# A graph attention kernel: each group's last chunk of rows fetched by SyncE transfers with register offsets instead of a GpSimd gather

**Trace summary.** The page is one execution under the profiler, slowest core; times in us unless marked ns, Lnnn a source line. Parts: engine busy times, 40 slices in busy tenths (PEclk is TensorE's granted clock), DMA queues, the critical chain, the costliest instruction groups (busy, mean ns, idle before and its releaser), DMA issues. The chain is left out here.

```text
span 5497.0 us, 102617 instructions
## 1 busy us (share of the span) xinstructions
PE 3011.6 (55%) x23513; PEld 2363.7 (43%) x23525; DVE 4065.0 (74%) x14407; ACT 1348.8 (25%) x4964; POOL 3357.5 (61%) x3535
## 2 busy tenths in 40 slices
PE   4331114565666666666665676665665666566562
PEld 1221013454544444455554445444444544444451
DVE  9999996677676777777676657767777676777777
ACT  3442222221212122121212432121211212121125
POOL 0000007777777777777777267777777777777770
PEclk9655556777777777777777667777776777777675
DMA  3000003222222222222222522222222222222223
GB/s 66 0 0 0 0 4 89 55 55 53 52 55 55 55 55 51 55 54 55 55 55 51 99 62 55 55 55 55 55 55 54 52 55 55 55 54 55 53 49 71
DMA packets 260902, 276.45 MB, mean 50 GB/s; under 512 B 166869, under 2 KB 175285, under 8 KB 260526
## 3 DMA queue, kind: packets, MB, share of 16 engines
q0 software_dynamic: 112640, 115.57, 10.8%
q1 hardware_dynamic: 147886, 157.55, 9.8%
HBM read 256.78 MB, written 16.09 MB: 50 GB/s over the span
## 5 line engine op out<-in xcount | busy, mean ns | idle before, releaser
L769 POOL DMA_INDIRECT G<-rows,ixs x3456 | 3281.7, 950 | 1072.1 <-issue 1023.2
L939 DVE SCALAR_TENSOR_TENSOR acc<-acc,aS,psY 65x128 f32 x3520 | 1206.4, 343 | 817.1 <-PE psY L833 557.9
L784 PE MATMUL psX<-PT,oht 128*128 x3532 | 946.6, 268 | 1182.8 <-DVE logit L898 1042.1
L833 PE MATMUL psY<-G,wr 128*65 128x128 f32 x7040 | 1287.4, 314 | 182.5 <-DVE acc L939 163.3
L898 DVE CUSTOM_DVE_ANT_0 junk<-psX,G 128x192 f32<-128x192 f32 x3520 | 1157.3, 346 | 221.9 <-DMA G<-rows,ixs 178.7
L784 PEld LDWEIGHTS psX<-PT,oht 128*128 128x128 bf16 x3532 | 410.4, 116 | 1476.5 <-issue 1462.3
L833 PEld LDWEIGHTS psY<-G,wr 128*65 128x65 f32 x7040 | 896.5, 163 | 272.9 <-issue 237.1
L787 PE MATMUL psX<-v2lo,oht 128*128 128x128 bf16 x3532 | 958.4, 271 | 0.0
L786 PE MATMUL psX<-v,oht 128*128 128x128 bf16 x3532 | 956.5, 271 | 0.0
L785 PE MATMUL psX<-PTlo,oht 128*128 x3532 | 934.7, 265 | 0.1
L862 ACT ACTIVATE wr<-G,wS 128x64 f32<-128x64 f32 x3520 | 862.9, 334 | 0.0
(11 more groups left out here) (176 smaller groups left out, 2281.2 us busy)
## 6 DMA issues: line engine op xcount, KB each, us to landing
tb<-types_lin SPq DMA_DIRECT2D x222, 512.0 KB
G<-rows,ixs POOLq DMA_INDIRECT x3520, 2.4
G<-rows SPq DMA_DIRECT2D x28, 224.0 KB, 4.7
res<-rows SPq DMA_DIRECT2D x28, 224.0 KB, 4.8
mt<-marks_d SPq DMA_DIRECT2D x110, 48.1 KB
rows<-G SPq DMA_DIRECT2D x2, 1568.0 KB, 12.4
rows<-G SPq DMA_DIRECT2D x14, 224.0 KB, 3.6
rows<-res SPq DMA_DIRECT2D x14, 224.0 KB, 4.3
```

The costliest lines, as they stand in the source:

```text
L769: nc.gpsimd.indirect_dma_start(G[:, p, u, L:L + D], None, tab[hop], bass.IndirectOffsetOnAxis(ap=ixs[:, p, u:u + 1], axis=0)).then_inc(gat ...
L784: nc.tensor.matmul(x[:, 0:L], piece, PT[:, bass.ds(first, L)], start=True, stop=False)
L833: nc.tensor.matmul(psY[:, v % 8, :], wr[:, v // 16, v % 16, :], G[:, pq, v, 0:L], start=True, stop=True).then_inc(y_ok, 1)
L939: nc.vector.scalar_tensor_tensor(spot, spot, aS[:, pq, v:v + 1], psY[:, v % 8, :], ALU.mult, ALU.add).then_inc(acc_ok, 1)
```

**Starting point.**

| What | Before |
|---|---|
| Timed runs (2) | 5499.69 and 5500.91 us, median 5500.3 us |
| Profiled execution: span | 5497.0 us |
| GpSimd busy | 3357.5 us (61%) |
| VectorE busy | 4065.0 us (74%) |
| TensorE matmul busy | 3011.6 us (55%), mean granted clock 0.699 |
| ScalarE busy | 1348.8 us (25%) |
| DMA, mean over the span | 50 GB/s |

**Reference program.**

```python
def _hop(emb, head, tail, rel_e, W, N):
    a_input = jnp.concatenate([emb[head], emb[tail]], axis=-1)
    e = jax.nn.leaky_relu(jnp.sum(a_input @ W * rel_e, axis=-1), 0.2)
    seg_max = jax.ops.segment_max(e, head, num_segments=N)
    ex = jnp.exp(e - seg_max[head])
    denom = jax.ops.segment_sum(ex, head, num_segments=N)
    alpha = ex / denom[head]
    agg = jax.ops.segment_sum(emb[tail] * alpha[:, None], head, num_segments=N)
    return agg + emb
# x: (12500, 64) float32; src, dst, edge types: (212500,) int32; 64 edge types
for _ in range(2):
    emb = _hop(emb, head, tail, rel_e, W, N)
    emb = emb / jnp.maximum(jnp.linalg.norm(emb, axis=-1, keepdims=True), 1e-12)
    res = 0.5 * res + emb
out = _layernorm(x + res)
```

**Patch.** From a hop's second group on (groups 1 to 54), GpSimd leaves out the gather of chunk 31. SyncE loads the 128 byte offsets of that chunk's rows (`ri`), reads them into registers eight at a time and sends one transfer of 256 bytes for each row. The first 32 rows go when the buffer is free (`sc_ok`), the next 32 behind the second load of types, the last 64 behind the wait for `acc_ok`. VectorE waits for them (`rowg`) before the logit of chunk 31. The sort stage also writes the table of offsets (payload with the type bits cleared, times 4) to HBM in two stores.

```diff
...
+                for k in range(2):
+                    nc.vector.tensor_scalar(tailr[k].rearrange("p b c -> p (b c)"), typi[:, k * COLS // 2:(k + 1) * COLS // 2], -T, 2,
+                                            ALU.bitwise_and, ALU.logical_shift_left).then_inc(tail_ok, 1)
+                dve.wait_ge(tail_ok, 2)
...
+                def tails_of(g):
+                    return tails_lin[bass.ds((g * CG + CG - 1) * L, L)].rearrange("(a e) -> a e", a=1)
...
                 @block.sync
                 def _(sp):
...
+                    sp.dma_start(ri[0:1, 1, :], tails_of(1)).then_inc(ril, 16)
+
+                    flat = tab[hop].rearrange("n d -> (n d)").bitcast(u8)
+
+                    def rows(p, e0, e1):
+                        for e in range(e0, e1, 8):
+                            regs = [sp.alloc_register(f"tail{next(serial)}") for _ in range(8)]
+                            sp.reg_load(regs, ri[0:1, p, e:e + 8])
+                            for i, r in enumerate(regs):
+                                at = sp.snap(r, donate=True, min_val=0, max_val=N * ROW)
+                                sp.dma_start(G[e + i:e + i + 1, p, CG - 1, L:L + D].bitcast(u8), flat[bass.ds(at, ROW)].rearrange("(a d) -> a d", a=1)).then_inc(rowg[p][e // 32], 16)
 
                     def step(g, p, k, logits, sums):
                         if not logits:
                             return
+                        given = reached(g, 1)
                         if reached(g, 1):
                             sp.wait_ge(oht_ok, O0 + 4 * g)
                             sp.sem_inc(sp_turns, 1)
                         sp.dma_start(tb[:, 1, :], types_lin[bass.ds(g * 2 * HL + HL, HL)].partition_broadcast(2 * T)).then_inc(tbl[1], 16)
+                        if given:
+                            sp.wait_ge(ril, 16 * (hop * NGRP + g))
+                            sp.sem_inc(sp_turns, 1)
+                            if reached(g, 2):
+                                sp.wait_ge(sc_ok, C0 + CG * (g - 1))
+                                sp.sem_inc(sp_turns, 1)
+                            rows(p, 0, 32)
                         sp.wait_ge(oht_ok, O0 + 4 * g + 2)
                         sp.sem_inc(sp_turns, 1)
                         sp.dma_start(tb[:, 0, :], types_lin[bass.ds(g * 2 * HL + 2 * HL, HL)].partition_broadcast(2 * T)).then_inc(tbl[0], 16)
+                        if given:
+                            rows(p, 32, 64)
...
                         sp.dma_start(fd[0:1, p, :], first_ix[bass.ds(g, 1), :]).then_inc(fdl[p], 16)
+                        if given:
+                            sp.dma_start(ri[0:1, 1 - p, :], tails_of(g + 1)).then_inc(ril, 16)
+                            rows(p, 64, L)
                     steps(sp, step)
...
                         for u in range(CG):
...
+                            if u == CG - 1 and reached(g, 1):
+                                continue
...
-                                    dve.wait_ge(gath[p][j], 128 * (hop * USES[p] + k + 1))
+                                    if j < 3:
+                                        dve.wait_ge(gath[p][j], 128 * (hop * USES[p] + k + 1))
+                                    else:
+                                        dve.wait_ge(gath[p][j], 112 * (hop * USES[p] + k + 1) + (16 * (hop + 1) if p == 0 else 0))
+                                if u == CG - 1 and reached(g, 1):
+                                    for quarter in range(4):
+                                        dve.wait_ge(rowg[p][quarter], 512 * (hop * (USES[p] - (p == 0)) + k + p))
```

More of the change, by code:

```diff
@@ L7, in gnn_kernel @@
 def gnn_kernel(nc, x, src, dst, etype, rel, W, out):
-    f32, i32, bf16, u16 = mybir.dt.float32, mybir.dt.int32, mybir.dt.bfloat16, mybir.dt.uint16
+    f32, i32, bf16, u16, u8 = mybir.dt.float32, mybir.dt.int32, mybir.dt.bfloat16, mybir.dt.uint16, mybir.dt.uint8
     ALU, ACT, AX = mybir.AluOpType, mybir.ActivationFunctionType, mybir.AxisListType
@@ L27, in gnn_kernel @@
     RP, RC = 125, E // 125
+    ROW = 4 * D
+    assert T == D
     assert RP * RC == E and E + N <= L * COLS
@@ L42, in gnn_kernel @@
     marks_d = nc.dram_tensor("marks_d", [COLS, MW], f32, kind="Internal").ap()
+    tails_lin = nc.dram_tensor("tails_lin", [COLS * L], i32, kind="Internal").ap()
     firsts = nc.dram_tensor("firsts", [COLS], f32, kind="Internal").ap()
@@ L158, in gnn_kernel @@
             w_tr, w_ev, pt_tr, pt_ev, pt_mm, pt_out, pt_hi, pt_mid, prepb = (sem(n) for n in ("w_tr", "w_ev", "pt_tr", "pt_ev", "pt_mm", "pt_out", "pt_hi", "pt_mid", "prepb"))
-            marked, ends_ok, typ_ok, ends_out, ends_in, chain_ok, first_in, metaw = (sem(n) for n in (
-                "marked", "ends_ok", "typ_ok", "ends_out", "ends_in", "chain_ok", "first_in", "metaw"))
+            marked, ends_ok, typ_ok, tail_ok, ends_out, ends_in, chain_ok, first_in, metaw = (sem(n) for n in (
+                "marked", "ends_ok", "typ_ok", "tail_ok", "ends_out", "ends_in", "chain_ok", "first_in", "metaw"))
             k_rdy, v_rdy, k_tr, v_tr, k_ev, v_ev, held_ok = (sem(n) for n in ("k_rdy", "v_rdy", "k_tr", "v_tr", "k_ev", "v_ev", "held_ok"))
+            tailr = [t.bitcast(i32).rearrange("p (b c) -> p b c", c=L) for t in (held[:, :], swap[:, :, :].rearrange("p k n -> p (k n)"))]
             held_at = []
@@ L244, in _ @@
                 sp.dma_start(types_lin.rearrange("(b p e) -> p b e", p=L, e=L), typb[:, :, :]).then_inc(metaw, 16)
+                sp.wait_ge(tail_ok, 2)
+                for k in range(2):
+                    sp.dma_start(tails_lin[k * COLS * L // 2:(k + 1) * COLS * L // 2].rearrange("(b p e) -> p b e", p=L, e=L), tailr[k]).then_inc(metaw, 16)
                 sp.wait_ge(ends_ok, 1)
@@ L258, in _ @@
                 sp.dma_start(first_ix, chix[:, :]).then_inc(metaw, 16)
-                sp.wait_ge(metaw, 64)
+                sp.wait_ge(metaw, 96)
             @block.gpsimd
@@ L632, in gnn_kernel @@
         tbl = [sem(f"tbl{p}") for p in range(2)]
+        ril = sem("ril")
+        rowg = [[sem(f"rowg{p}{j}") for j in range(4)] for p in range(2)]
         lr_ok, cst, acc0, oht_ok, x_ok, lg_ok, lt_ok, az_ok, row_ok, d_ok, col_ok, ae_ok, ar_ok, w_ok, ws_ok, sc_ok, y_ok, acc_ok = (sem(n) for n in (
@@ L677, in gnn_kernel @@
                 fd = sb(s2, f"fd{hop}", [1, 2, CG], i32)
+                ri = sb(s2, f"ri{hop}", [1, 2, L], i32)
                 logit = sb(s2, f"logit{hop}", [L, 2, CG])
@@ L752, in step @@
                         sp.dma_start(fd[0:1, p, :], first_ix[bass.ds(g, 1), :]).then_inc(fdl[p], 16)
+                        if given:
+                            sp.dma_start(ri[0:1, 1 - p, :], tails_of(g + 1)).then_inc(ril, 16)
+                            rows(p, 64, L)
                     steps(sp, step)
+                    sp.wait_ge(ril, 16 * (hop + 1) * NGRP)
                 @block.gpsimd
```

**Effect.** Change in run time: +41.5%.

The changed kernel takes 7782.6 us (two runs, 7780.8 and 7784.5) where the kernel before takes 5500.3 us: 1.4155 times as long, 95% interval 1.4114 to 1.4196. The 2,282 us more are 21.1 us for each of the 108 changed groups.

What follows compares the result with a forecast made beforehand. SyncE was to replace GpSimd as the bound: 51 us of rows plus 7 us of other work, 58 us a group against 40.2, adds 1,920 us over 108 groups, to about 7,400 us; expected 7,300 us, range 6,200 to 8,700.

Steps and rivals of the forecast that it cites:

- GpSimd bounded the edge stages: Edge stages: GpSimd's 797 gathers at 1.255 us each, 40.2 us for a group's 32, set the period; VectorE waits for them.
- one gather of 32 was worth 135 us: GpSimd, 108 changed groups: one gather fewer saves 1.25 us a group, 135 us in all, the most the change can win.
- SyncE would become the bound: SyncE's queue: with 128 added transfers a group it needs about 58 us, against 40.2 us a group before.
- The price of sending one row: SyncE's queue: a row's transfer, with register address but no wait, costs 0.40 us; 128 of them 51 us a group.
- All the rest of SyncE's work: SyncE, each group: five old transfers, the index load and 16 register loads add 7 us, by estimate.
- The sum, 58 us a group: SyncE's period: 51 us of rows plus 7 us of other work; stages grow by 1,920 us to about 7,400 us.
- The time forecast, 7,300 us: Whole kernel: 7,300 us expected, range 6,200 to 8,700; slower by over 2% given a chance of 0.89.
- The case worked out for 0.32 us a row: SyncE's queue, cheaper rows: a period of about 47 us a group and 6,250 us in all.
- The reason given why nothing would hide it: Each group's end: the last 64 rows need the free buffer and VectorE needs them for the last chunk, so groups wait.
- The strongest way to the other side: SyncE: address work overlaps issue, 128 rows take 36 us, under 38.9 us; time 5,370 us; faster by over 2% given 0.07.
- The two stores and VectorE passes in the sort: Sort stage ahead of the edge stages: two added VectorE passes and two stores cost a few us.

**Why the prediction was right in direction and near in size, and which steps missed.**

The main cause: 128 transfers of one row each, with 16 register loads, fill SyncE's queue for 61.4 us a group, against the 40.2 us that 32 gathers took on GpSimd. VectorE can finish a group only when its rows have come (it waited 2,269 us for them), and GpSimd only then gets a free buffer. Inside the loop SyncE works through its list without a wait and sets the period. 108 x (61.4 - 40.2) = 2,290 us, and 2,282 us were measured. When SyncE sent only the last 64 of the 128 rows, and GpSimd gathered the other 64, the kernel took 5501.8 us, as before the change.

- That GpSimd bounded the edge stages, and that one gather of 32 was worth 135 us: right. With the gather left out and nothing in its place the kernel took 5370.9 us, 134 us less than the kernel before beside it (5505.2 us). This is all that the change could win, and it is 17 times smaller than what it cost.
- That SyncE would become the bound: right. Its waits inside the groups fell from 3,878 us to 17 us over the run.
- The price of sending one row, put at 0.40 us, between two prices read from neighbouring transfers in the trace (0.32 us with fixed addresses, 0.48 us with addresses worked out in a loop): too high. With the register loads taken out, 64 rows took 20.89 us, 0.326 us each, 41.7 us a group and not 51. The register offset shows in the trace as one MOVE of 29 ns ahead of the transfer; the longer gap in the loop held a wait, a semaphore instruction and more arithmetic, and none of these belongs to a row. The lower of the two prices was the right one.
- All the rest of SyncE's work, put at 7 us: too low, and this is the term that was missed. With the registers loaded once a hop the kernel took 6348.0 us, so 16 loads a group cost 13.3 us, 0.83 us each. The old transfers (six a group in the trace, not the five that were counted, as the types go in two halves), the load of offsets and the loop take the remaining 61.4 - 41.7 - 13.3 = 6.4 us. The loads stood in this lump without a price, though the trace of the kernel before had one: a load of eight registers took VectorE 597 ns in the median, and a load of two or six took TensorE 812 ns. Sixteen of them at these prices are 9.6 to 13.0 us, more than the whole lump.

```profile
L932 DVEq TENSOR_LOAD <-fd x440: 590/597/847, 893.6 to 5388.6; - x147
L778 PEldq TENSOR_LOAD <-fp x882: 534/812/1014, 862.2 to 5359.7; - x177
```

- The sum, 58 us a group: the two misses, 9 us too much and about 13 us too little, nearly cancelled, and the period was 61.4 us. The time forecast, 7,300 us (the sum itself gave 7,400 us), lay 6% under the 7,783 us measured and the range held it; that it came so near is luck. With the row at its true price and the lump left at 7 us, the same sum would have given 41.7 + 7 = 48.7 us a group and about 6,420 us. The case worked out for 0.32 us a row has a slip as well: 128 x 0.32 + 7 is 48 us, not 47, and the time about 6,340 us, not 6,250.
- The reason given why nothing would hide it, that the last 64 rows can only be sent when the buffer is free and VectorE needs them: wrong. SyncE's list of waits in the changed kernel has no wait for a free buffer. With just these late 64 rows sent by SyncE there was no loss (5501.8 us). With all 128 sent into a tile that nobody reads and VectorE waiting for none of them, the kernel still took 7747.0 us, and VectorE waited 2,484.5 us for the loads of types behind them. It is the length of the queue that costs, not the lateness of the rows.
- The strongest way to the other side, 0.28 us a row with 128 rows at 36 us and so under 38.9 us: it left out the 7 us that the prediction itself gave to the rest. With them it is 43 us, over 38.9, and the time about 5,800 us, so by the prediction's own terms even this case was no gain. The trace shows why it didn't come either. The transfer alone holds the queue for 228 ns, MOVE and the gaps around it bring a row to 0.326 us, and the loads come on top.

The Trainium skill, page "DMA: Bandwidth & Descriptors", section "Issuing engines are not separate DMA queues", says that the time to initiate a transfer on a sequencer "is usually small relative to the DMA itself". For a single row the trace agrees: its issue held the queue for 0.23 us, and VectorE went on 1.4 us after the last issue began. But rows went out every 0.42 us (64 in 27.11 us), so that their landings overlap, while the issues of one queue add up: 128 times 0.326 us are 41.7 us of the group's 61.4.

The Trainium skill, page "DMA: Bandwidth & Descriptors", section "Latency and other measured facts", puts the floor of a register load at about 600 ns. On SyncE the trace agrees with it as a floor: 683 ns at least, 782 ns in the median, for eight registers. On VectorE the shortest load of eight took 590 ns, and on TensorE, which loads two or six here, 534 ns, a little under it.

The two stores and VectorE passes in the sort, forecast to cost a few us, cost nothing that shows: the first hop's first load went out at 856.96 us in the changed kernel and at 857.69 us before. The growth of the groups alone, 108 x 21.2 us, comes within 10 us of the measured difference.

**What to carry to other kernels.**

Before moving work to an idle engine, count that engine's instructions for one period and price each from its own rows, the small helpers (register loads, address moves) with the transfers; an idle queue has a capacity in issues. Here a row with its share of a load cost 0.326 + 0.83 / 8 = 0.43 us, so the 40.2 us of a group, less the 6.4 us of the other work, had room for about 79 rows, an estimate that lies between the 64 that cost nothing and the 128 that cost 21 us. One gather of 128 rows on GpSimd takes 1.255 us from one to the next, 9.8 ns a row; sent one by one with registers they cost 0.43 us a row, 44 times as much. Work whose readers can wait is not free in an in-order queue: every load behind it waits too.

**What the runs showed of the hardware.**

- The issue of a one-row transfer from SyncE held its queue for 228 ns in the median (227 at least) in every kernel, whether 64 or 128 went out a group, and whether the offset was fresh or reused. So the issue did not get longer with more transfers on their way.
- The 13,824 small transfers did not slow GpSimd's gathers: 944 ns on average in the changed kernel, 950 ns before.
- In the changed kernel the step from a group's last row to the next group's first load is 3.0 us in one group of a pair and 0.3 us in the other (from 3045.93 + 27.11 to 3076.05, and from 3108.75 + 27.03 to 3136.15), which makes groups of 62.7 and 60.1 us; the longer one is where the loop jumps back. With half of the rows in the loop's body the step with the jump took 0.7 us (2045.88 + 26.71 to 2073.32) and the one without it 0.4 us. With all rows and the registers loaded once a hop, it took 4.8 us with the jump (2002.15 + 20.89 to 2027.88). So taking the loads out made the jump 1.8 us dearer, 0.9 us a group, and a load by itself is worth nearer (13.3 + 0.9) / 16 = 0.89 us than 0.83, by estimate. Why the jump costs more in the bodies with 128 rows a group was not tried.
